# Macaron layer on one core: a one-tile opening, the last dense layer expert by expert, and a reordered entry into attention

**Trace summary.** One profiled execution on the slowest core, in us unless ns is written; L12 is line 12 of the kernel. 1 busy time (PEld: TensorE's weight loads), 2 busy tenths in 40 slices (PEclk: granted clock), 3 DMA queues, 4 the chain that ended last, 5 costly groups with the idle time before them and its releaser, 6 DMA issues.

```text
span 417.8 us, 8293 instructions
## 1 busy us (share of the span) xinstructions
PE 405.2 (97%) x2891; PEld 309.7 (74%) x2891; DVE 296.4 (71%) x1010; ACT 296.6 (71%) x815; POOL 210.6 (50%) x298
## 2 busy tenths in 40 slices
PE   7999987999999999999999999999999999999995
PEld 6767765677777777776778877777877766779783
DVE  6817488988988676998876587888677998444201
ACT  3485686888887776878885588887776889724462
POOL 5363137766686542865663456666542865411000
PEclk9999999999999999999999999999999999999999
DMA  7990610001000000010000001000000000002411
GB/s 224 254 299 1 199 54 3 0 2 51 2 2 2 0 2 2 14 37 2 2 2 2 0 2 53 1 2 2 0 2 2 1 2 1 2 2 53 149 50 51
DMA packets 24084, 15.95 MB, mean 38 GB/s; under 512 B 7086, under 2 KB 20844, under 8 KB 24044
## 3 DMA queue, kind: packets, MB, share of 16 engines
q1 hardware_dynamic: 23888, 15.37, 13.1%
q10 hardware_dynamic: 156, 0.07, 0.1%
HBM read 12.29 MB, written 1.05 MB: 32 GB/s over the span
## 4 chain that ended last, share of the span: by engine, by line
PE 82%; ACT 6%; DVE 6%; SPq 3%; DMA 2%; issue 0%
PE bank L975 16%; PE bank L959 15%; PE bank L946 14%; PE bank L984 7%; PE bank L803 6%; PE bank L874 5%; PE bank L863 5%; PE bank L804 5%; PE bank L805 5%; ACT prob L506 3%; DMA probT<-in_L_attn_W_v 2%; PE bank L907 2%; PE bank L849 1%; PE bank L823 1%; SPq L310 1%; DVE prob L701 1%
## 5 line engine op out<-in xcount | busy, mean ns | idle before, releaser
L392 POOL TENSOR_TENSOR prob<-prob,row_rec 128x128 f32<-128x128 f32 (+3 forms) x256 | 177.5, 726 | 130.9 <-DVE row_rec L708 130.8
L506 ACT ACTIVATE prob<-prob,neg_max 128x128 f32<-128x128 f32 (+3 forms) x256 | 140.6, 553 | 51.1 <-DVE neg_max L701 51.1
L701 DVE CUSTOM_DVE_ANT_0 prob<-bank,mask 128x128 f32<-128x128 f32 (+3 forms) x256 | 109.4, 484 | 12.3 <-PE bank L946 12.0
L959 PE MATMUL bank<-ident,prob 128*128 128x128 f32 x640 | 85.8, 273 | 2.5 <-DVE probT L717 2.1
L959 PEld LDWEIGHTS bank<-ident,prob 128*128 128x128 f32 x640 | 74.9, 141 | 16.0 <-DVE probT L717 2.7
L975 PE MATMUL bank<-probT,v_sb 128*64 128x256 f32 (+3 forms) x512 | 76.0, 439 | 0.0
L717 DVE COPY probT<-bank 128x512 f32<-128x512 f32 (+1 forms) x96 | 56.4, 596 | 23.4 <-PE bank L959 21.3
L975 PEld LDWEIGHTS bank<-probT,v_sb 128*64 128x64 f32 x512 | 33.9, 136 | 42.8 <-issue 38.2
L516 ACT COPY probT<-bank 128x512 f32<-128x512 f32 (+1 forms) x96 | 48.6, 513 | 15.3 <-PE bank L959 13.3
L506 ACT ACTIVATION_READ_ACCUMULATOR prob<-prob,neg_max 128x1 f32 x256 | 48.7, 190 | 0.0
L946 PE MATMUL bank<-k_hi,q_lo 64*128 64x128 f32 (+3 forms) x256 | 45.1, 346 | 0.6 <-DVE probT L717 0.4
(11 more groups left out here) (72 smaller groups left out, 558.6 us busy)
## 6 DMA issues: line engine op xcount, KB each, us to landing
w_sb<-in_L_ffn_w SPq DMA_DIRECT2D x32, 256.0 KB, 4.4
x_res<-in_L_attn_resid_stream SPq DMA_DIRECT2D x4, 256.0 KB, 3.8
xcur_hi<-xT_hi SPq DMA_DIRECT2D x4, 256.0 KB, 2.3
xcur_lo<-xT_lo SPq DMA_DIRECT2D x4, 256.0 KB, 3.0
out_x<-x_res SPq DMA_DIRECT2D x4, 256.0 KB, 2.4
probT<-in_L_attn_W_q SPq DMA_DIRECT2D x1, 512.0 KB, 7.5
probT<-in_L_attn_W_k SPq DMA_DIRECT2D x1, 512.0 KB, 9.5
probT<-in_L_attn_W_v SPq DMA_DIRECT2D x1, 512.0 KB, 7.5
```

The costliest lines, as they stand in the source:

```text
L392: pool.tensor_tensor(chunk, chunk, row_rec[:, p % 2, s:s + 1].broadcast_to([P, P * (qi + 1)]), ALU.mult).then_inc(prob_ready, 1)
L506: act.activation(chunk, chunk, ACT.Exp, bias=neg_max[:, p % 2, s:s + 1], scale=-1.0, accum_out=row_sum[:, p % 2, s:s + 1]).then_inc(exp_do ...
L701: dve.tensor_tensor_reduce(prob[:, p % 2, h, Q_AT[qi]:Q_AT[qi] + w], src, mask[:, S - w:S], -SCALE, BIG, ALU.add, ALU.min, neg_max[:, p % ...
L959: ins = pe.transpose(bank[:, at + (qi - key) * P:at + (qi - key + 1) * P], prob[:, p % 2, h, Q_AT[qi] + key * P:Q_AT[qi] + (key + 1) * P], ...
```

**Starting point.**

| what | value |
|---|---|
| time, median of 3 (lowest to highest) | 419.64 us (419.38 to 421.34) |
| the profiled execution: time, span | 419.58 us, 417.8 us |
| granted TensorE clock, mean | 0.999 |
| busy: TensorE matmul | 405.2 us (97%) |
| busy: VectorE, ScalarE, GpSimd | 296.4, 296.6, 210.6 us |
| chain that ended last, by engine | PE 82%, ACT 6%, DVE 6%, SPq 3%, DMA 2% |

**Reference program.**

```
def ffn(x):                                # applied twice, with the same weights
    xa = layernorm(x, ln_g, ln_b) @ attn_w + attn_b + x
    g  = xa.reshape(2, 8, 128, 128)        # 2 micro-batches, 8 experts, 128 tokens
    h  = gelu(einsum('metd,edf->metf', g, w1) + b1)      # 128 -> 512, per expert
    y  = einsum('metf,efd->metd', h, w2) + b2            # 512 -> 128
    return gelu(y @ next_w + next_b)

x = x + 0.5 * ffn(norm(x))
x = x + causal_attention(norm(x))          # 16 heads of 64, own layer norm, scale 1/8
x = x + 0.5 * ffn(norm(x))
```

**Modification.**

- Opening: tile 0 of sequences 0 and 2 is loaded, normed, transposed and sent through the dense product alone; expert 0 starts on it, and the other six tiles follow. VectorE waits for the transposed constants before all of this.
- `next_dense` runs per expert with tokens on partitions (two 128x128 products), so the transposes back are gone. VectorE adds the bias from a broadcast row (`next_bias`), ScalarE applies gelu in place, VectorE adds the residual per expert; the output leaves in eight transfers of two tiles.
- The casts of the projection weights move from ScalarE to GpSimd, after the norms of the first block.
- Entry into attention: the residuals of experts 6 and 7 of the first block go to GpSimd, one projection of v moves ahead of step 0, and in steps 0 and 1 the evacuations of q and k come earlier. The norm of sequence 1 moves from steps 1 to 2 into 2 to 3, and an addition of b_o one step later.

The core of the diff:

```diff
+            sp.dma_start(expert_tiles(x_res, 0), expert_tiles(x_dram, 0)).then_inc(x_first_in, 16)
-            power(0, slice(TB, 2 * TB))
-            power(1, slice(TB, 2 * TB))
-            power(0, slice(0, TB))
-            power(1, slice(0, TB))
+            for count, cols, width in ((1, slice(0, 2 * TB, TB), 2), (2, slice(TB + 1, 2 * TB), TB - 1),
+                                       (2, slice(1, TB), TB - 1)):
+                pool.wait_ge(var_ready, count)
+                pool.tensor_tensor(st_rstd[:, 0:2, cols], st_var[:, 0:2, cols],
...
+            pool.wait_ge(wproj_in, 48)
+            pool.wait_ge(normed_once, NT)
             for i in range(3):
+                pool.tensor_copy(wproj_hi[:, i, :], wproj[:, i, :]).then_inc(wsplit_hi, 1)
...
+            for e in (E - 2, E - 1):
+                pool.wait_ge(o_ready, e + 1)
+                tiles = expert_tiles(x_res, e)
+                flat = zT[:, e % 2, 0:MB * P]
+                pool.tensor_tensor(flat, flat, half_pow[:, 0:1].broadcast_to([P, MB * P]), ALU.mult).then_inc(o_halved, 1)
+                pool.wait_ge(o_halved, e - E + 3)
+                pool.tensor_tensor(tiles, tiles, o_sb[e % 2], ALU.subtract).then_inc(resid_last, 1)
...
+                def finish(e):
+                    n = f * E + e
+                    act.wait_ge(o_biased, n + 1)
+                    act.activation(o_sb[e % 2], o_sb[e % 2], ACT.Gelu).then_inc(o_ready, 1)
...
-                        output(e)
-                        if f == 0 and k == 0 and e < 3:
-
-                            act.wait_ge(wproj_in, 48)
-                            act.copy(wproj_hi[:, e, :], wproj[:, e, :]).then_inc(wsplit_hi, 1)
...
+            def opening():
+                rest = range(1, TB)
+                dve.wait_ge(x_first_in, 16)
+                first_stats(range(1), 0)
+                first_stats(rest, 2)
+                dve.wait_ge(rstd_ready, 1)
+                for n in range(2):
+                    scale_tile(x_norm2, n, 2 * n, 0, TB, normed_twice)
+                for n in range(2):
+                    scale_tile(x_norm, n, 2 * n, 0, 0, normed_once)
+                dve.wait_ge(rstd_ready, 2)
+                for t in rest:
+                    scale_tile(x_norm2, 0, 0, t, TB, normed_twice)
+                dve.wait_ge(first_attn_full, 1)
+                dve.wait_ge(first_x0T_ready, 1)
+                dve.tensor_tensor(first_pair(x0T), pair_view(N_BANK[0]), first_pair(x0T), ALU.add).then_inc(xattn_ready, 2)
...
+            def next_bias(f, e):
+                n = f * E + e
+                dve.wait_ge(next_full, n + 1)
+                if e >= 2:
+                    dve.wait_ge(resid_done, resids(f, e - 2))
+                dve.tensor_tensor(o_sb[e % 2], o_view(e), nb_row[:].broadcast_to([P, MB, D]), ALU.add
+                                  ).then_inc(o_biased, 1)
+
+            def residual(f, e):
+                dve.wait_ge(o_ready, f * E + e + 1)
+                tiles = expert_tiles(x_res, e)
+                dve.scalar_tensor_tensor(tiles, o_sb[e % 2], 0.5, tiles, ALU.mult, ALU.add).then_inc(resid_done, 1)
...
-            dve.wait_ge(x_in[0], 16)
-            norm_stats(0, 0)
...
             dve.wait_ge(consts_ready, 1)
-            front_one(0, 0, 0)
-            front_add(0, 0)
+            opening()
...
+            def first_expert():
...
+                pe.matmul(pair_view(N_BANK[0]), wattn[:], first_pair(xT), start=True, stop=True).then_inc(first_attn_full, 1)
+                rest_transposes(x_norm2, REST_N_BANK[0], 0, normed_twice, 2).then_inc(nT_full, 1)
+                pe.wait_ge(xattn_ready, 2)
+                hidden(0, 0)
+                rest_transposes(x_norm2, REST_N_BANK[1], 2, normed_twice, TB + 1).then_inc(nT_full, 1)
+                rest_dense(0)
+                rest_transposes(x_norm, REST_X0_BANK[0], 0, normed_once, 2).then_inc(x0T_full, 1)
+                rest_transposes(x_norm, REST_X0_BANK[1], 2, normed_once, TB + 1).then_inc(x0T_full, 1)
+                rest_dense(1)
+                output(0, 0)
...
+                for m in range(MB):
+                    ins = pe.matmul(O_BANK[i][:, m * P:(m + 1) * P], yT[:, k + 2 * m, i * P:(i + 1) * P], wnext[:],
+                                    start=True, stop=True)
+                ins.then_inc(next_full, 1)
...
             def ffn_from_experts(f):
                 experts(f, 0)
-                front_transposes(f, 1)
-                next_dense(f, 0)
-                attn_dense(f, 1)
-                back(f, 0)
+                second_dense(f)
+                next_dense(f, TB - 2)
+                next_dense(f, TB - 1)
                 experts(f, 1)
+                next_dense(f, E - 2)
+                if f == 0:
+                    project_qk(0, 0, 0, banks[6])
+                next_dense(f, E - 1)
```

More of the change, by code:

```diff
@@ L49, in macaron_kernel @@
     NW = 4
-    C_LNG, C_LNB, C_ATTNB, C_NEXTB, C_ALNW, C_ALNB = range(6)
-    C_B2 = 6
+    C_LNG, C_LNB, C_ATTNB, C_ALNW, C_ALNB = range(5)
+    C_B2 = 5
     C_B1 = C_B2 + E
@@ L92, in norm_of, with scaled @@
         return NORMS.index((phase, b))
-    def scaled(n, which):
-        return (2 * (1 - which) + n + 1) if n < 2 else n + 3
+    def scaled(n):
+        return n + 2
     def once_before(n):
@@ L171, in macaron_kernel @@
         hT = prob[:].rearrange("p a b c -> p (a b c)")[:, 0:2 * FC * MB * P].rearrange("p (a c t) -> p a c t", a=2, c=FC)
-        oT = zT[:, 0:2, :]
+        o_sb = [zT[:, i, 0:MB * P].rearrange("p (m d) -> p m d", m=MB) for i in range(2)]
         yT = x_norm[:].rearrange("p (b t) d -> p b (t d)", b=B)
@@ L182, in macaron_kernel @@
         bo_in = sem("bo_in")
+        nb_in = sem("nb_in")
         bo_added = sem("bo_added")
@@ L335, in _ @@
                 load_expert(1, e)
[L336 to L339, removed]
+            for e in range(E):
+                sp.wait_ge(resid_done, resids(1, e))
+                sp.dma_start(expert_tiles(out_dram, e), expert_tiles(x_res, e)).then_inc(out_done, 16)
+            sp.wait_ge(out_done, 16 * E)
         @block.gpsimd
@@ L423, in ffn, with hidden @@
             def ffn(f):
-                def hidden(e):
+                def hidden(e, chunks=range(FC)):
                     par = e % 2
-                    for c in range(FC):
+                    for c in chunks:
                         if c % 2 == 0:
@@ L438, in output, with rest_affine @@
                                    bias=consts[:, C_B2 + e:C_B2 + e + 1]).then_inc(y_ready, 1)
+                def finish(e):
[3 more added lines that the diff above has]
+                def first_expert():
+                    act.wait_ge(first_nT_full, 1)
+                    act.activation(first_pair(xT), pair_view(N_BANK[0]), ACT.Identity,
+                                   scale=consts[:, C_LNG:C_LNG + 1], bias=consts[:, C_LNB:C_LNB + 1]
+                                   ).then_inc(first_nT_ready, 1)
+                    act.wait_ge(first_x0T_full, 1)
+                    act.activation(first_pair(x0T), pair_view(X0_BANK[0]), ACT.Identity,
+                                   bias=consts[:, C_ATTNB:C_ATTNB + 1]).then_inc(first_x0T_ready, 1)
+                    rest_affine(0)
+                    hidden(0, (0, 1))
+                    rest_affine(1)
+                    hidden(0, (2, 3))
+                    output(0)
+                def rest_affine(j):
+                    act.wait_ge(nT_full, j + 1)
+                    act.activation(xT[:, PAIRS_OF_SEQUENCES[0][j], REST], REST_N_BANK[j][:, REST], ACT.Identity,
+                                   scale=consts[:, C_LNG:C_LNG + 1], bias=consts[:, C_LNB:C_LNB + 1]
+                                   ).then_inc(nT_ready, 1)
                 def experts(k):
-                    hidden(TB * k)
+                    if f == 0 and k == 0:
+                        first_expert()
+                    else:
+                        hidden(TB * k)
                     for e in range(TB * k, TB * k + TB):
@@ L449, in experts @@
                             qk_high(1, k_hi, 0, C_BK, banks[5])
-                        output(e)
-                        if f == 0 and k == 0 and e < 3:
-                            act.wait_ge(wproj_in, 48)
-                            act.copy(wproj_hi[:, e, :], wproj[:, e, :]).then_inc(wsplit_hi, 1)
[L456 to L465, removed]
-                if f == 0:
[L468 to L476, removed]
+                        if k == 0 and e == TB - 1:
+                            norm_affine(f, 1)
+                        if f + e > 0:
+                            output(e)
+                experts(0)
+                finish(TB - 2)
+                finish(TB - 1)
+                experts(1)
+                finish(E - 2)
+                if f == 0:
+                    qk_high(2, q_hi, 0, C_BQ, banks[6])
+                finish(E - 1)
                 if f == 0:
@@ L528, in step @@
                     exp_chunk(g, p, s)
```

(208 more changed lines are left out.)

101 lines of the change are left out of this document (64 added, 37 removed).

**Effect.** Run time went down by 0.51%.

The changed kernel takes 418.45 us (median of 9, 417.48 to 419.04), the kernel before beside it 420.94 us (median of 9, 419.38 to 421.34). The ratio is 0.9949, 95% interval 0.9931 to 0.9966: faster by 0.5% (0.6% by the two medians alone), where 0.8% was forecast (419.6 to 416.3 us). The kernel before itself has runs of 419.4 to 421.0 us, with a mean granted clock of 0.998 to 1.000, and runs of 420.9 to 422.8 us, with 0.994 or 0.995, and the profiled execution that the prediction rests on is one of the first kind (419.58 us, 0.999).

The account below looks back on a forecast made before the run. TensorE, busy 97% of the span, was taken to set the pace in both feed-forward parts. From 419.6 us, opening with attention's start took off 1.7 and the tail 1.6, giving 416.3 us, range 413.0 to 419.0.

Parts of the forecast that it names:

- VectorE's early wait for the constants: Opening: VectorE waits for constants before its first statistics, eating most of the single-tile front's saving; hidden(0) at about 12.2 us.
- The opening: Up to expert 4: hidden(0) about 12.2 us, hidden(1) near 19 us; net about 0.5 us later into expert 4.
- Attention's start: Steps 0 and 1: residual, transposes back and statistics leave the chain; only 2.2 us counted as saved, exponentials being nearly continuous.
- The tail: After the last expert: bias, product, gelu and VectorE's residuals take about 3.1 us instead of 4.68; saves 1.6 us.
- The way to slower: GpSimd's weight casts start late, hold up norms feeding the first projection; with the longer opening 421.5 us; chance of slower 0.11.

**Why the forecast of faster was right, and its size too large.**

The main cause of the outcome: the change is two things with opposite signs. With the opening of before put back and all the rest of the change kept, the kernel took 414.34 us (ratio to the kernel before 0.9866); the new one-tile opening gives back 4.1 us of that, and 418.45 us is left. About half of what it gives back is TensorE running at half its rate in the opening: the first expert's eight matmul records took 3.71 us, and 1.79 us once idle matmuls kept TensorE busy over the opening, which alone brought the kernel to 416.42 us. The rest is VectorE's early wait for the constants: the first expert starts no earlier than before, so the 2.3 us of work on the other six tiles that now lies behind it is not repaid; with that wait alone moved the kernel took 415.27 us.

- **The opening was put at +0.5 us up to expert 4; it was +2.71 us. This is the step that failed: it had no term for TensorE at half its rate.** The forecast put the first expert's hidden layer at 12.2 us and the second expert's near 19 us; they began at 13.11 and 21.08 us. It allowed 6.8 us between the two; the stretch took 7.97 us in the changed kernel and 5.80 us with the gaps filled (12.94 to 18.74 us). Most of the late start has the same cause: the dense product ahead of the first expert took 1.19 us, and 0.62 us in the run with idle matmuls in the first gap only, where the first expert began at 12.40 us. From the second expert to expert 4 the forecast left 15.7 us, and it took 15.81, so the work and the waits behind the opening were sized rightly.
- **How the lower rate came about.** Five idle matmuls that TensorE had after the constants are gone, VectorE's first statistics wait for the constants until 6.38 us, and TensorE stands idle for 3.71 us; after that the single tile comes in small pieces with gaps, and TensorE runs at half its rate until about 17 us. Which of these pauses matters isn't separated: with the first one filled the granted clock still fell to 0.50 in the profiled run, and in the two profiled runs with all of them filled the first expert took 1.79 and 1.80 us. In the first of these expert 4 started at 34.54 us, where the forecast's own sum gave about 34.7 us. That agreement is in part luck: the first expert started 0.7 us later than forecast, and the stretch behind it was 1 us shorter.
- **Where the 4.8 us lie.** Expert 4 starts at 36.89 us, and at 32.10 us with the old opening put back. The terms: a start 0.34 us later (13.11 against 12.77); 1.85 us for the hidden layer (3.71 against half of 3.72) and 0.26 us for three transposes (0.59 against 0.33) at the lower rate; and 2.29 us of transposes and dense products of the other six tiles that used to lie ahead of the first expert and now lie behind it (0.33 + 0.65 + 0.66 + 0.65 at full rate). Sum 4.74 us. The last term is not lost work: it is repaid if the first expert starts that much earlier, and here it did not start earlier at all.
- **VectorE's early wait for the constants was rightly named as eating the gain of the single tile.** Moved to the first use of the constants, it let the first expert start at 9.54 instead of 13.11 us, and the kernel took 415.27 us; with TensorE kept busy as well, 413.5 us. That is 0.8 us below the kernel with the old opening, but the intervals of the two ratios to the kernel before overlap (0.9805 to 0.9878, and 0.9843 to 0.9888). So even with both mended the runs don't show that the one-tile opening pays.
- **Attention's start was put at -2.2 us; it was -1.59 us.** The residual (1.21 us) and the statistics did leave the chain of the first steps, but the exponentials of ScalarE and VectorE's mask operations closed up behind them; the forecast had allowed for this and counted 0.6 us too much as gain. With the opening of before put back the same stretch gained 1.72 us (36.48 to 34.76 us), so the opening isn't the reason. This is read from the chains; no run takes the entry apart.
- **The tail was put at -1.6 us; it was -1.74 us to the last residual**, plus 0.6 us from the last transfer, which is half as large and wasn't counted. The forecast's sum for the tail after the change, 3.1 us, came out (3.02 us) by some luck: the terms that it names add up to 2.64 us, and it had only the residual of expert 6 in the tail, where the chain also has that expert's product, bias addition and gelu (0.46, 0.44 and 0.42 us). With the last layer of two more experts moved behind the last output the kernel took 419.5 us and the tail lost 1.6 us, so work done under the other experts is what keeps it short.
- **The way to slower didn't happen.** It was that GpSimd, busy with the casts of the weights, would be late with the reciprocal roots of the norms, for 421.5 us, a time with no sum behind it. GpSimd held nothing up: the last subtraction that belongs to the casts ended at 39.35 us, and GpSimd then sat idle for 2.22 us until VectorE's variances for the next root were there.
- **The basis.** The forecast started from 419.6 us, near the lower end of the times that the kernel before has; its median over nine runs is 420.94 us. Against that the change saved 2.5 us, against 419.6 us it would be 1.2 us.

On the rate, the Trainium skill, page "TensorE: Matmul & The Clock Gate", Part 1, says that "the default state is throttled, and activity releases the throttle", with two clocks, 1.2 and 2.4 GHz. The traces agree: with the idle matmuls in the first gap only, the granted clock of the profiled run went from 1.00 to 0.50 when the first expert's hidden layer began and back at 16 us, and its eight records took 3.66 us, against 1.79 us with all gaps filled.

**What to carry to other kernels.**

Starting on a small piece early is worth only as much as the start really moves: write down what is pushed behind the piece (here 2.3 us) and what gates its first operation (here a wait for constants that the operation didn't use). Where small pieces with gaps come first, as here, price TensorE's first matmuls at the lower of its two rates unless the trace shows them at the higher one, or fill the gaps with idle matmuls and look at the length of single records. Spreading the last layer over the experts before it shortened the tail by about what was forecast from the rows (1.74 us, forecast 1.6).

**What the runs showed of the hardware.**

- The profile's granted clock can miss a low stretch: in the changed kernel it reads 1.00 in every window of the opening, while the eight records of the first hidden layer took 3.71 us, and 1.79 us with TensorE kept busy. The mean of a run misleads too: six runs of the changed kernel read 0.991 or 0.992 and took 417.7 to 418.6 us, the two that read 1.000 took 418.7 and 419.0 us. The length of records decides.
- The clock fell without a long pause: with VectorE's wait moved, TensorE's longest pause after its first matmuls was 0.94 us (6.0 to 6.9 us), and the granted clock went from 1.00 to 0.50 at about 8.7 us.
- The same opening ran at different rates in different runs: the first hidden layer took 3.71 us in the changed kernel and 2.63 us in the one that differs from it only in the tail. With TensorE kept busy in the opening (and VectorE's wait left where it was), four runs lay within 0.4 us, against 1.6 us for the nine of the changed kernel; with the wait moved as well, three of four lay within 0.4 us and the fourth 1.8 us above them.
- The casts of 128x1024 numbers took 1.04 to 1.25 us on GpSimd and 1.04 to 1.12 us on ScalarE, so moving them cost next to nothing in engine time.
